# Chunk 0 in passes of 8, 8 and 16 tiles; two score products ahead of early maxima; POOL's low halves after the second row's split

### Which function is being tuned?

```python
t = einsum('bchw,oc->bohw', x, Wt) + bt          # x: (8, 192, 64, 64), Wt: (288, 192)
Q, V, K = t[:, :96], t[:, 96:192], t[:, 192:]    # 96 channels each, N = 4096 pixels
score = einsum('bcq,bck->bqk', Q, K) / sqrt(96)
index = softmax(score, axis=1)                   # over the queries q, for each key k
out = einsum('bcq,bqk->bck', V, index)
y = einsum('bchw,oc->bohw', out, Wd) + bd + x
```

### What does the change do?

Chunk 0's passes take 8, 8 and 16 tiles in place of 8, 12 and 12, so pass 1 needs 8 maxima in place of 12 and pass 2 needs 16 in place of 12. `lo_scores` of tiles 0 and 1 are issued ahead of the maxima (1, 2) and (1, 3). POOL makes the low half of tile 0 and then waits for the second row's split (`max_rows_done` 4) before those of tiles 1 to 7, in another order with the low halves of V. q4's second copy on ACT and its low half on POOL move behind pass 0, and those of q5 to q7, k1 and k2 somewhat back. By tile number the turns of V stay where they were.

```diff
...
     WARM_BETWEEN = 6
     S_RING = 3
+    LO_AHEAD = 2
     M_RING = 2
     P_RING = 5
     LAG = 2
...
-    FIRST_QBS = (0, 2, 5, CHUNKS)
+    FIRST_QBS = (0, 2, 4, CHUNKS)
     FIRST = len(FIRST_QBS) - 1
     PASSES = [(0, KT * a, KT * b) for a, b in zip(FIRST_QBS, FIRST_QBS[1:])] + [(c, 0, QT) for c in range(1, CHUNKS)]
     LAST_PASS = len(PASSES) - 1
...
     Y_USES = [(name[0], int(name[1:])) for name in "v0 v1 v2 v3 v4 v5 v6 v7 f0 k5 k6 k7".split()]
-    Y_AT = {(0, 2): ("v", 2), (0, 6): ("v", 3),
-            (1, 1): ("v", 4), (1, 5): ("v", 5), (1, 9): ("v", 6),
-            (2, 1): ("v", 7),
+    Y_AT = {(0, 2): ("v", 2), (0, 6): ("v", 3), (1, 1): ("v", 4), (1, 5): ("v", 5), (2, 1): ("v", 6), (2, 5): ("v", 7),
             (3, 6): ("k", 5), (3, 11): ("k", 6), (3, 16): ("k", 7)}
-    FACTOR_AT = (2, 3)
-    WD_AT = (2, 6)
-
-    RAW_HI_AT = {(0, 0): ("q", 5), (0, 2): ("q", 6), (0, 4): ("q", 7), (0, 6): ("k", 1), (2, 3): ("k", 2),
-                 (2, 8): ("k", 3), (3, 2): ("k", 4)}
-    RAW_COPY_AT = {(1, 0): ("q", 5), (1, 2): ("q", 6), (1, 4): ("q", 7), (1, 7): ("k", 1), (2, 4): ("k", 2),
-                   (2, 9): ("k", 3), (3, 3): ("k", 4)}
+    FACTOR_AT = (2, 7)
+    WD_AT = (2, 9)
+
+    RAW_HI_AT = {(0, 0): ("q", 5), (0, 2): ("q", 6), (0, 4): ("q", 7), (0, 6): ("k", 1), (2, 8): ("k", 2),
+                 (2, 12): ("k", 3), (3, 2): ("k", 4)}
+    RAW_COPY_AT = {(0, 7): ("q", 4), (1, 2): ("q", 5), (1, 4): ("q", 6), (1, 6): ("q", 7), (2, 3): ("k", 1),
+                   (2, 10): ("k", 2), (2, 14): ("k", 3), (3, 3): ("k", 4)}
...
             copied_v_lo(0)
             pool.wait_ge(max_rows_done, 2)
-            for i in range(2, 5):
-                copy_lo("q", i)
+            copy_lo("q", 2)
+            copy_lo("q", 3)
             copied_v_lo(1)
-            for g in range(4):
-                pool_lo(g)
+            pool_lo(0)
+
+            pool.wait_ge(max_rows_done, 4)
+            pool_lo(1)
+            pool_lo(2)
             copied_v_lo(2)
-            for g in range(4, 8):
-                pool_lo(g)
+            pool_lo(3)
+            pool_lo(4)
+            pool_lo(5)
             copied_v_lo(3)
+            pool_lo(6)
+            pool_lo(7)
             first_parts(0)
+            copy_lo("q", 4)
+            copied_v_lo(4)
             copy_lo("q", 5)
-            copied_v_lo(4)
             copy_lo("q", 6)
+            copied_v_lo(5)
             copy_lo("q", 7)
-            copied_v_lo(5)
-            copy_lo("k", 1)
-            copied_v_lo(6)
             pool.wait_ge(wd_landed, 16)
             pool.wait_ge(scale_step, V_POWER_KNOWN)
             nc.gpsimd.tensor_tensor(wd_in[0:L, :], wd_in[0:L, :], v_power[0:L, :].broadcast_to([L, C]), ALU.mult)\
                 .then_inc(wd_scaled, 1)
             first_parts(1)
+            copied_v_lo(6)
+            copy_lo("k", 1)
             copied_v_lo(7)
-            copy_lo("k", 2)
             pool.wait_ge(first_joined, FIRST - 1)
             pool.wait_ge(factor_done, 1)
             nc.gpsimd.tensor_tensor(acc_first[:, :, :, 0:L + 1].rearrange("p f s v -> p (f s) v"),
...
             pool.wait_ge(wd_scaled, 1)
             pool.wait_ge(wd_hi_done, 1)
             nc.gpsimd.tensor_tensor(wd_lo[:, :], wd_in[:, :], wd_hi[:, :], ALU.subtract).then_inc(wd_done, 1)
+            copy_lo("k", 2)
             copy_lo("k", 3)
             for c in range(CHUNKS - 1):
...
             spread_stats()
             make_tile("q", 6)
             make_tile("v", 6)
+            turn_v(0)
             max_product(0, 0)
             max_product(0, 1)
             make_tile("q", 7, 0, 2)
...
             make_tile("q", 7, 2, 4)
             max_product(0, 3)
             make_tile("q", 7, 4, 5)
-            turn_v(0)
             max_product(0, 4)
             make_tile("v", 7, 0, 2)
             max_product(0, 5)
...
             max_product(1, 1)
             make_tile("k", 4)
             turn_v(1)
+            for g in range(LO_AHEAD):
+                lo_scores(g)
             for n in range(2, EARLY_MAXES):
                 max_product(1, n)
...
                     if g == TILES - 1:
                         last_scores()
                         continue
-                    lo_scores(g)
+                    if g >= LO_AHEAD:
+                        lo_scores(g)
                     hi_scores(g)
                     for of, n in maxima_at(p, r)[0]:
                         max_product(of, n)
...
             raw_to_sbuf("q", 6)
             tile_hi("q", 1)
             raw_to_sbuf("v", 6)
+            turned_v_hi(0)
             raw_hi("q", 2)
             raw_hi("q", 3)
-            turned_v_hi(0)
             raw_to_sbuf("q", 7)
+            raw_copy("q", 2)
+            raw_copy("q", 3)
+            raw_to_sbuf("v", 7)
             raw_hi("q", 4)
-            raw_to_sbuf("v", 7)
-            for i in range(2, 5):
-                raw_copy("q", i)
             raw_to_sbuf("k", 3)
             raw_to_sbuf("k", 4)
             turned_v_hi(1)
...
```

### What did one profiled run look like?

How to read it: one execution, slowest core, us unless ns; L and a number is a source line. 1 busy time by engine, 2 the same in 40 slices (tenths; PEclk the granted TensorE clock), 3 DMA queues, 4 the chain that set the end, 5 groups by cost and what they waited for, 6 DMA issues and landing times.

```text
span 429.0 us, 10638 instructions; the slowest of 8 cores (427.5 to 429.0 us)
## 1 busy us (share of the span) xinstructions
PE 413.8 (96%) x3368; PEld 273.4 (64%) x3368; DVE 367.5 (86%) x625; ACT 318.6 (74%) x619; POOL 64.1 (15%) x69
## 2 busy tenths in 40 slices
PE   7998898999999999999999999999999999999996
PEld 6654455656666666666666666666667666666664
DVE  5969869999888998899989998899999998966655
ACT  4956786678877777767777677777777777778893
POOL 5524744141411010000000010001000100000000
PEclk9999989999999999999999999999999999999998
DMA  7701000000000010002000110001000200010201
GB/s 184 252 12 46 3 2 1 2 2 3 2 2 0 21 57 2 2 2 73 3 2 2 38 38 2 3 21 55 2 2 2 75 2 1 2 46 32 74 2 38
DMA packets 9732, 11.87 MB, mean 28 GB/s; under 512 B 3646, under 2 KB 4752, under 8 KB 9680
## 3 DMA queue, kind: packets, MB, share of 16 engines
q1 hardware_dynamic: 9492, 11.01, 9.2%
q10 hardware_dynamic: 188, 0.19, 0.2%
HBM read 7.81 MB, written 3.15 MB: 26 GB/s over the span
## 4 chain that ended last, share of the span: by engine, by line
PE 87%; DVE 5%; issue 3%; ACT 2%; DMA 1%; POOL 0%; SPq 0%; DVEq 0%; ACTq 0%; POOLq 0%
PE acc_bank L668 29%; PE m_bank L540 13%; PE s_bank L643 12%; PE s_bank L630 12%; PE s_bank L631 12%; DVE part_max L982 3%; DMA x_stage<-x_parts 1%; PE y_bank L718 1%; PE y_bank L716 1%; PE y_bank L717 1%; PE y_bank L704 1%; DVE p_lo L1096 1%; PE y_bank L601 1%; ACT p_hi L881 1%; PE acc_bank L561 0%
## 5 line engine op out<-in xcount | busy, mean ns | idle before, releaser
L881 ACT ACTIVATE p_hi<-s_bank 128x512 f16<-128x512 f32 x255 | 151.5, 594 | 88.7 <-PE s_bank L643 88.5
L1096 DVE TENSOR_TENSOR p_lo<-s_bank,p_hi 128x512 f16<-128x512 f32 x247 | 169.3, 685 | 38.1 <-ACT s_bank L889 36.1
L982 DVE TENSOR_REDUCE part_max<-m_bank 128x1 f32<-128x512 f32 x256 | 172.3, 680 | 8.7 <-PE m_bank L540 8.2
L889 ACT ACTIVATE s_bank<-s_bank 128x512 f32<-128x512 f32 x247 | 147.4, 597 | 0.0
L668 PE MATMUL acc_bank<-v_ops,p_hi 128*128 128x193 f16 x1024 | 147.0, 246 | 0.2
L668 PE MATMUL acc_bank<-v_ops,p_lo 128*128 128x97 f16 x1024 | 141.0, 207 | 0.2 <-DVE p_lo L1096 0.2
L668 PEld LDWEIGHTS acc_bank<-v_ops,p_hi 128*128 128x128 f16 x1024 | 100.1, 98 | 14.6 <-issue 1.2
L668 PEld LDWEIGHTS acc_bank<-v_ops,p_lo 128*128 128x128 f16 x1024 | 98.9, 97 | 16.2 <-issue 4.9
L540 PE MATMUL m_bank<-q_hi,k_hi 96*128 96x512 f16 x256 | 97.7, 382 | 7.5 <-DVE part_max L982 6.4
L643 PE MATMUL s_bank<-k_hi,q_hi 98*128 98x512 f16 x255 | 97.4, 382 | 0.0
L630 PE MATMUL s_bank<-k_lo,q_hi 96*128 96x512 f16 x255 | 97.0, 380 | 0.1
(11 more groups left out here) (167 smaller groups left out, 270.4 us busy)
## 6 DMA issues: line engine op xcount, KB each, us to landing
x_stage<-x_parts SPq DMA_DIRECT2D x16, 256.0 KB, 7.3
y_sb<-x SPq DMA_DIRECT2D x8, 384.0 KB, 3.6
y<-y_sb SPq DMA_DIRECT2D x14, 192.0 KB, 2.1
y<-y_sb SPq DMA_DIRECT2D x4, 96.0 KB, 1.9
k_hi<-max_rows SPq DMA_DIRECT2D x20, 1.0 KB, 2.0
k_hi<-k_hi SPq DMA_DIRECT2D x2, 96.0 KB, 2.1
w_in<-w_parts ACTq DMA_DIRECT2D x1, 144.0 KB, 3.1
w_in<-w_parts SPq DMA_DIRECT2D x1, 144.0 KB, 3.3
```

What stands on the lines that cost most here:

```text
L881: nc.scalar.activation(p_hi[:, g % P_RING, :], s, ACT.Exp, bias=P_SHIFT, scale=exp_scale)
L889: nc.scalar.activation(full, s, ACT.Exp, bias=P_SHIFT, scale=exp_scale).then_inc(p_done, 1)
L982: nc.vector.tensor_reduce(part_max[:, kt, qb:qb + 1], m_bank[number % M_RING][:, :], axis=AX.X, op=ALU.max).then_inc(max_taken, 1)
L1096: nc.vector.tensor_tensor(p_lo[:, g % P_RING, :], s_bank[g % S_RING][:, :], p_hi[:, g % P_RING, :], ALU.subtract).then_inc(p_lo_done, 1)
```

### What were the times without the change?

| | before |
|---|---|
| time, median of 3 runs | 431.58 us (431.04 to 432.23) |
| the profiled execution: its own time, its span | 430.56 us, 429.0 us |
| spans of cores 0 to 7 | 428.9, 427.5, 428.7, 428.9, 429.0, 427.5, 428.2, 428.6 us |
| busy: PE, DVE, ACT, POOL | 413.8 (96%), 367.5 (86%), 318.6 (74%), 64.1 us (15%) |
| chain that ended last: PE, DVE, issue, ACT | 87%, 5%, 3%, 2% |

### Faster or slower?

New time over old: 0.9934, so faster.

The kernel takes 428.77 us (median of six runs, 428.17 to 428.86 without the slowest) against 431.47 us before (six runs): 2.7 us less, ratio 0.9934 (0.9921 to 0.9947). The slowest of the six took 448.46 us, with four cores at a lower mean clock (0.93 to 0.94); such runs come with the kernel before too (one of 453.1 us), and all ranges here leave them out. The profiled execution took 428.82 us; its cores span 427.1, 425.8, 426.6, 427.3, 426.9, 425.9, 426.0 and 426.7 us.

What follows compares the result with a forecast made beforehand. In tiles 0 to 7 no engine was taken as full; the chain ran through DVE's maxima and POOL's low halves. 1.2 us (POOL) plus 0.7 us (clock) made 1.9 us: 429.7 us predicted, range 428.0 to 431.9.

Steps and rivals of the forecast that it cites:

- the clock dip: After PE's gap five of eight cores run slower; 1.4 us on these, counted at half, as PE keeps some 0.8 us gap.
- The second row's split, beside POOL, is the costly spot: Tiles 0 to 7: its second operation takes 0.99 us for 4 elements while POOL subtracts; PE then idles 1.74 us.
- 1.2 us, as POOL would run nearly without a gap: Behind the earlier split, POOL's last low half ends about 1.2 us earlier, counted as the gain of the stretch.
- The low half of tile 1 waits for the split: The price of holding POOL: tile 1's low half goes from 46.3 us to about 47.9 us.
- The score products of tiles 0 and 1, issued ahead of two early maxima: ACT, idle 1.44 us there, starts 0.4 us earlier; nothing more counted.
- a dip on all cores: Holding POOL delays tiles 1 to 3, PE drains, all cores dip, some 1 us more: 432.6 us; slower given 0.13.

### Why was the prediction right, and where it missed?

The main cause of the 2.7 us: before, DVE split the second row of maxima, two operations on 4 elements a partition, while POOL was subtracting. They took 0.74 and 0.99 us, where they take 0.17 and 0.16 us alone, the next maximum came late, and TensorE stood idle for 1.74 us. Behind that gap its clock fell to the lower level (granted clock 0.50) on five of eight cores. The change splits the row earlier and holds POOL meanwhile, so the operations take 0.17 and 0.16 us. The kernel went from 431.47 to 428.77 us. The second operation of the first row's split serves as a mark: behind it the cores scatter little. Counted from the mark, the second row's split starts 3.9 us earlier (7.4 us in place of 11.3 us). From the mark to the end of the span, the slow cores go from 390.7 to 388.0 us: 1.6 us of that is the clock dip, 1.1 us is waiting, as the three cores that never dipped go from 389.1 to 388.0 us.

- *The second row's split, beside POOL, is the costly spot.* Right. With the one wait added that keeps POOL still during the split, and nothing else changed, the kernel took 428.43 us against 431.33 us. With the new passes alone, where the split fell into a pause of POOL (0.31 and 0.16 us), it took 427.97 us. Two cures for one wait: their gains do not add. The Trainium skill, "SBUF — State Buffer", section "SBUF: two separate sides", says that GpSimd shares a pair of ports with some kinds of VectorE operations, and that whichever starts first keeps it for its whole instruction. The rows agree: before, on core 4, the first operation ended at 50.39 us, as POOL's operation on V did (49.48 + 0.89 = 50.37 us), while a reduction out of PSUM beside POOL kept its 0.69 us.
- *The clock dip, put at 1.4 us and counted at half (0.7 us), as PE would keep a gap.* This is the term that was mis-sized: the dip cost 1.6 us, and all of it came back. PE did keep a gap, 1.27 us in place of the predicted 0.8, and yet no core dipped. That the dip follows from the 1.74 us gap is shown: with that gap filled by seven matmuls of ones, and the stretched split left as it was, all cores stayed at 1.00, took 389.1 to 389.4 us from mark to end, and the kernel took 429.63 us against 431.38 us. How long a gap may be before a core dips is not shown; 1.74 to 1.76 us was enough on five cores and not on three, 1.27 us was not on any.
- *1.2 us, as POOL would run nearly without a gap and end its last low half so much earlier.* The size came out (1.1 us, on the cores that never dipped), but by luck, as its account was wrong. POOL ended its last low half only 0.4 us earlier on those cores (19.34 us behind the mark against 19.75): it still stood idle for 1.38 us, until ACT had copied a part of V that the new order puts ahead of the low halves of tiles 6 and 7. DVE's first low half, of tile 8, came 0.8 us earlier (19.9 to 19.1 us behind the mark), and another 0.3 us was won by DVE's copy of the sums at the chunk's end (65.7 to 64.6 us). That last part also shows with the passes alone (1.7 us by tile 8, 2.0 us at the chunk's end) and not with the hold alone (1.4 and 1.4), so it goes with where the passes are cut; why was not tried.
- *The low half of tile 1 waits for the split and ends at 47.9 us in place of 46.3.* It ended at 48.1 us on core 4, but the mark of that execution lay 0.6 us later; counted from the mark the delay was 1.2 us (8.0 to 9.2 us) in place of 1.6. And it was more than a delay that POOL makes good: with POOL's wait taken out of the whole change the kernel was 0.4 us faster from mark to end (387.6 against 388.0 us), though the split's second operation was stretched to 0.98 us.
- *The score products of tiles 0 and 1, issued ahead of two early maxima, start ACT 0.4 us earlier, worth nothing more.* The start was right, 0.47 us (4.14 to 3.67 us behind the mark). It was worth 0.3 us at the end: the whole change without them took 388.3 to 388.6 us from mark to end, against 387.9 to 388.2 us.
- What the prediction did not see is that the change also loses. With the new passes alone the kernel took 387.1 us from mark to end, 0.9 us less than with the whole change, and its shortest span of a core was 424.9 to 425.0 us in all four runs, against 425.7 us and more. Taking POOL's wait out of the whole change gives back 0.4 us of the 0.9. What stays between that kernel and the passes alone holds a wait of PE of 0.82 us for the stretched split, and what was moved (copies of q4 to q7, k1 and k2, POOL's order, the first turn of V); these were not parted. With the passes and the score products ahead, and nothing else, one execution took 386.6 us from mark to end, but the shortest spans of its other three runs were 0.9 to 1.2 us longer, so no gain over the passes alone is shown.

In sum the forecast was 1.9 us and the time lost 2.7 us: 0.9 us too little for the clock, 0.1 us too much for the waits. The way in which it would have been slower, a dip on all cores, did not come.

### What carries over to other kernels?

A tiny VectorE operation in the critical path should not run beside GpSimd subtractions: four elements took 0.99 us in place of 0.16. Look where such an operation falls, and try to move it into a pause of GpSimd before holding GpSimd back, as the hold has its own price: here it gained 1.4 to 3.0 us from mark to end where a gap of 1.74 us followed the split, and lost 0.4 us behind the new passes. Where cores of one program differ by a fixed amount, compare their granted clock stretch by stretch, and look for the idle gap ahead of it; filling that gap with filler matmuls both tests the cause and gives the time back.

### What did the runs show of the hardware?

- One gap of 1.74 to 1.76 us on TensorE, on all eight cores, was followed by half the clock on five and on none of the other three: 1.6 us of difference to the end. The five had reached the first row's split at 37.8 to 38.3 us of their spans, the three at 38.4 to 38.8 us.
- From the first row's split on, cores at the same clock agree within 0.3 us in an execution (one core of one kernel was 0.5 us longer), while the whole spans scatter by 1 to 2 us. A difference of 0.3 us between two kernels could be read there that medians of four runs did not resolve. But one profiled execution can be a lucky one: 386.6 us from mark to end was not borne out by the spans of three further runs.
- A VectorE operation of 0.16 us that started in a pause of 0.15 us between two GpSimd operations kept its 0.16 us; asked for at the same distance from the mark (7.7 us) without the pause, it took 0.98 us.
